# Channel attention: where in a round the reciprocal, its transfers and the finishing stand

### What does this kernel compute?

```python
def _L1_xattn_ref(qkv, y):          # qkv: normalised x, y: ctx_2048, both (32, 64, 256)
    q = qkv.reshape(bs * 16, 4, length)
    k = v = y.reshape(bs * 16, 4, -1)
    weight = jnp.einsum('bct,bcs->bts', q * scale, k * scale)
    weight = softmax(weight, axis=-1)
    a = jnp.einsum('bts,bcs->bct', weight, v)
    return a.reshape(bs, -1, length)

x = x + _L1_xattn_ref(_layernorm(x), ctx_2048)
x = x + _L1_ffn_ref(_layernorm(x), ...)      # mixture of experts
```

### What does the change do?

The reciprocal of a tile's sums is taken behind the first negation that follows a tile's last slot instead of behind the one after 4 slots, and one tile further back: `tile - 3` at slot 0 of a tile where it was `tile - 2` at slot 4, so half a round later. The statistics of a finished tile change places with it and go from slot 0 to slot 4. In SyncE's loop the reciprocal's transfer to DRAM and the two loads behind it are issued one round later than they were; the store stands at the head of the round, the loads three transfers of queries earlier in their round than before. GpSimd finishes a tile one round later. No operation is added or taken away, and no buffer changes.

```diff
         for n in range(TILES + 3):
             if 0 <= 2 * n - 1 < CH_HALVES:
                 load_max(2 * n - 1)
+            if 0 <= n - 3 < TILES:
+                store_inverse(n - 3)
             stage(2 * n - 1)
@@
             if n + 2 < TILES:
                 load_q(sp, n + 2, range(5, 9))
-            if 0 <= n - 2 < TILES:
-                store_inverse(n - 2)
+            if 0 <= n - 3 < TILES:
+                load_out(n - 3)
             if n + 2 < TILES:
                 load_q(sp, n + 2, range(9, CH_KEYROWS))
-            if 0 <= n - 2 < TILES:
-                load_out(n - 2)
@@ vector_step
-            if t % CH_SETS == CH_HALF and tile >= 2:
-                invert(dve, tile - 2)
-            if t % CH_SETS == 0 and SUBS <= tile < TILES:
+            if t % CH_SETS == 0 and tile >= 3:
+                invert(dve, tile - 3)
+            if t % CH_SETS == CH_HALF and tile >= SUBS:
                 measured(dve, tile - SUBS)
@@ gpsimd
-            if 0 <= tile - 2 < TILES:
-                finish(pool, tile - 2)
+            if 0 <= tile - 3 < TILES:
+                finish(pool, tile - 3)
```

### What does the profiler show before the change?

The page is one execution under the profiler, slowest core; times in us unless marked ns, Lnnn a source line. Parts: engine busy times, 40 slices in busy tenths (PEclk is TensorE's granted clock), DMA queues, the critical chain, the costliest instruction groups (busy, mean ns, idle before and its releaser), DMA issues.

```text
span 1904.8 us, 43494 instructions
## 1 busy us (share of the span) xinstructions
PE 1715.1 (90%) x15835; PEld 1014.5 (53%) x15896; DVE 1477.7 (78%) x2884; ACT 1025.8 (54%) x2056; POOL 718.4 (38%) x965
## 2 busy tenths in 40 slices
PE   5999999889999999979968986788778989999998
PEld 2666665556777777755544552222222456656555
DVE  5776666789989899848977889899999478666654
ACT  3656565355555555534336765788889433333222
POOL 4645321378767677512335453444531000000000
PEclk9999999999999999989988997999999999999999
DMA  9601110000000000000001212333321023222121
GB/s 257 175 24 51 30 41 2 7 18 20 15 12 11 12 5 6 2 9 1 1 1 40 58 36 60 86 94 92 98 73 44 16 84 98 76 74 67 57 84 50
DMA packets 87644, 94.62 MB, mean 50 GB/s; under 512 B 17568, under 2 KB 63264, under 8 KB 87456
## 3 DMA queue, kind: packets, MB, share of 16 engines
q1 hardware_dynamic: 83712, 87.76, 16.0%
q10 hardware_dynamic: 2976, 2.32, 0.5%
q0 software_dynamic: 768, 2.10, 0.4%
HBM read 78.51 MB, written 10.22 MB: 47 GB/s over the span
## 4 chain that ended last, share of the span: by engine, by line
PE 22%; DVE 14%; issue 6%; DMA 6%; POOL 3%; SPq 3%; ACT 1%; DVEq 0%; POOLq 0%; ACTq 0%
PE ps L292 18%; DVE arena L1655 6%; DMA ch_out<-arena 2%; POOL arena L1203 2%; SPq L1479 1%; DMA arena<-ch_inverse 1%; DMA ch_inverse<-arena 1%; PE ps L1923 1%; DMA arena<-ch_out 1%; PE ps L1616 1%; PE ps L1920 1%; DVE arena L2504 1%; DVE arena L2500 0%; DVE arena L1257 0%; DVE arena L2016 0%
## 5 line engine op out<-in xcount | busy, mean ns | idle before, releaser
L292 PE MATMUL ps<-arena 128*128 128x512 f16 (+6 forms) x6403 | 1083.5, 322 | 48.9 <-POOL arena L1203 11.1
L292 PEld LDWEIGHTS ps<-arena 128*128 128x128 f16 (+1 forms) x6464 | 601.3, 99 | 429.1 <-issue 30.4
L1641 ACT ACTIVATE arena<-ps 128x512 f32<-128x512 f32 x512 | 269.5, 597 | 73.9 <-PE ps L1565 70.5
L1655 DVE TENSOR_REDUCE arena<-ps 128x4 f32<-128x1024 f32 x256 | 292.6, 1211 | 3.7 <-PE ps L1558 3.3
L1616 PE MATMUL ps<-arena 128*32 128x256 f32 x2048 | 166.7, 399 | 0.2 <-ACT arena L1650 0.2
L2494 DVE TENSOR_TENSOR arena<-ps,arena 128x512 f32<-128x512 f32 x96 | 66.1, 688 | 127.5 <-ACT arena L2386 108.5
L1558 PE MATMUL ps<-arena 31*128 31x256 f16 x1024 | 103.7, 284 | 66.0 <-DVE arena L1655 62.0
L2386 ACT ACTIVATE arena<-ps 128x512 f32<-128x512 f32 x96 | 57.1, 596 | 179.2 <-PE ps L292 178.9
L1558 PEld LDWEIGHTS ps<-arena 31*128 31x128 f16 x1024 | 29.3, 93 | 173.7 <-DVE arena L1655 143.1
L1565 PE MATMUL ps<-arena 32*128 32x256 f16 x1024 | 117.8, 279 | 0.0
L1107 POOL TENSOR_TENSOR arena<-arena 128x512 f32<-128x512 f32 x96 | 98.7, 1042 | 46.2 <-DVE arena L232 44.8
(11 more groups left out here) (205 smaller groups left out, 2982.0 us busy)
## 6 DMA issues: line engine op xcount, KB each, us to landing
arena<-moe_cw SPq DMA_DIRECT2D x64, 192.0 KB, 2.8
arena<-moe_cw SPq DMA_DIRECT2D x64, 128.0 KB, 2.9
arena<-in_L_ffn_gate_up_proj SPq DMA_DIRECT2D x16, 384.0 KB, 3.4
ch_out<-arena SPq DMA_DIRECT2D x32, 128.0 KB
arena<-moe_cw SPq DMA_DIRECT2D x64, 64.0 KB, 2.7
ch_keys<-arena SPq DMA_DIRECT2D x48, 64.0 KB, 2.0
arena<-ch_keys SPq DMA_DIRECT2D x64, 48.0 KB
arena<-arena SPq DMA_DIRECT2D x192, 16.0 KB
```

What stands on the lines that cost most here:

```text
L292: last = nc.tensor.matmul(out, a, b, start=start and n == 0, stop=stop and n == len(pairs) - 1, skip_group_check=not group)
L1641: nc.scalar.activation(pT[:, b % 3, g], ps[:, T[n % len(T)], :].rearrange("p (u t) -> p u t", u=KD), ACT.Exp, scale=CH_SCALE).then_inc(s_e ...
L1655: nc.vector.tensor_reduce(m[:, half % 2, 2 * half_pair:2 * half_pair + 2, j, :], ps[:, bank(user):bank(user) + 2, :].rearrange("p g (u s) ...
```

### How long did it take before?

| what | value |
|---|---|
| time, median of 3 runs | 1905.09 us (1902.85 to 1906.1) |
| profiled execution: time, span | 1906.64 us, 1904.8 us |
| granted TensorE clock over the span | 0.973 |
| TensorE busy | 1715.1 us (90%) |
| VectorE busy | 1477.7 us (78%) |
| ScalarE busy | 1025.8 us (54%) |
| GpSimd busy | 718.4 us (38%) |
| `L1655` VectorE maximum over the keys, x256 | 292.6 us busy, mean 1211 ns, 3.7 us idle before them |
| `L1662` VectorE reciprocal, x16 | median 553 ns |

### What was expected?

VectorE was taken to bound the stage, with waits set by a ring: 1905.1 us less 17.1 us of waits for sums is 1888.0, with about 0.8 us given back for TensorE 1888.8 us, range 1885.5 to 1893.5.

### What happened to the run time?

Faster: a run takes 0.94% less time than it did.

The changed kernel takes 1886.69 us (median of 4 runs, 1881.96 to 1887.25) where the kernel before takes 1903.97 us (median of 4 runs, 1901.67 to 1906.1). The ratio is 0.9906 with a 95% interval of 0.9892 to 0.992: 17.3 us less by the medians. The prediction was 1888.8 us with a range of 1885.5 to 1893.5.

The account below looks back on a forecast made before the run.

Parts of the forecast that it names:

- The sum: Whole kernel: 1905.1 us less 17.1 us of VectorE's waits for sums is 1888.0; about 0.8 us given back makes 1888.8.
- the slack of the reciprocal: On VectorE the reciprocal would stand a whole round, 19.3 us, behind the round's start, with sums landing about 10 us in.
- the store's new place: SyncE issues the reciprocal's store at the next round's head, with no mid-round wait and its landing hidden; not priced separately.
- the loads' new place: In SyncE's queue, the load of the result no longer waits for the store's landing; no size given.
- the waits come from a ring: Reciprocal, store, spread load, GpSimd's finishing and value setting, SyncE's loads set when sums come; VectorE waits 17.1 us.
- a whole round between the sums' load and the reciprocal leaves VectorE no wait: With the reciprocal 19.3 us behind the round's start, VectorE should have no wait left there; 17.1 us would go.
- strongest way to the other side: SyncE's queue late with negated maxima, TensorE waits 2 us in each of 11 rounds: 1910 us; slower had chance 0.03.
- the swap of the statistics: On VectorE, reciprocal and statistics swap places; the work was taken as the same, with no cost or gain priced.
- the phase in the round: GpSimd still finishes about 2 us into the next round, so the sums land about 10 us into it.

### Why was the prediction right, and which of its steps were not?

**The sum was right.** The profile of before showed that VectorE had to wait 17.1 us for the channel sums ahead of ten reciprocals, that it waited for little else in the channel attention, and that without such waits a tile takes it 19.3 us. All of these waits went, 0.9 us came back as waits for TensorE's scores (1.6 to 2.5 us, forecast about 0.8), and the kernel fell from 1903.97 to 1886.69 us, ratio 0.9906 (0.9892 to 0.992), where 1888.8 us was forecast. About 1 us of the difference is the base: the sum began from 1905.1 us, the median of three runs, and the median of four is 1903.97. That the number came out is in part luck: the slack of the reciprocal and the store's new place, on which the prediction counted, did not bring it by themselves, as the steps below show; the loads' new place, which it did not price, had to come with them.

**The main cause.** SyncE's in-order queue and GpSimd form a cycle of their own. The queue loads the spread reciprocals, GpSimd finishes a tile with them and only then sets the next values, the queue's load of values waits for that, and behind it stand the store of a half, the load of the sums and the negated maxima. Before, a round of this cycle took 20.75 us, VectorE's own work 19.27 us a tile. After, the queue's round measured 19.09 us over eight tiles, so the cycle no longer held VectorE back (the queue, which had been behind, gained a little on it). In the eight rounds measured that is 13.3 us (166.0 - 152.75); ahead of them lay VectorE's first and longest wait for the sums, 4.9 us, which is gone too. The runs show that the length of this cycle decides, by cutting or keeping it. With GpSimd alone finishing a tile one round later on the kernel before, the queue no longer waited for GpSimd and the kernel took 1888.86 us instead of 1902.41. With everything one round later but the transfers at their old places the cycle kept its length and the kernel took 1900.76 us; one swap on GpSimd in that kernel, the values set ahead of the finishing, cut the cycle and gave 1884.69 us. In the table "everything one round later" means VectorE's and GpSimd's parts as in the changed kernel, and the reciprocals' store and the loads of the result in the changed kernel's round:

| kernel | queue's round, us | time, us | ratio to the kernel before |
|---|---|---|---|
| before | 20.75 | 1902 to 1904 | 1 |
| everything one round later, transfers at their old places | 20.75 | 1900.76 | 0.9991 (0.9973 to 1.0009) |
| everything one round later, transfers at their old places, the second half's maxima sent 2.9 us earlier | 20.57 | 1899.53 | 0.9984 (0.997 to 0.9998) |
| everything one round later, only the reciprocals' store at the head of the round | 20.07 | 1896.34 | 0.9961 (0.995 to 0.9972) |
| changed, but VectorE's reciprocal and statistics at their old places | 20.46 | 1896.08 | 0.9962 (0.9946 to 0.9979) |
| everything one round later, transfers at their old places, GpSimd sets the values ahead of finishing | 19.06 | 1884.69 | 0.9902 (0.9881 to 0.9923) |
| before, only GpSimd's finishing one round later | 19.23 | 1888.86 | 0.9919 (0.9888 to 0.9951) |
| changed | 19.09 | 1886.69 | 0.9906 (0.9892 to 0.992) |

(The rounds are means of eight, read from the load of the result in SyncE's timeline of one execution each, which took up to 4.5 us more or 4.0 us less than the median beside it.) The last three rounds are all at or under VectorE's 19.27 us, and the intervals of these kernels overlap. Among the others the times fall with the rounds (the first three kernels lie within 0.2% by the ratios), with one exception: with VectorE's part at its old places the round was 20.46 us but the time no longer than with 20.07. There it was not GpSimd that held the queue (1.5 us of waits for it from 1240 to 1420 us) but VectorE (18.1 us), which itself waited for the finishing. So a long round of the queue is the sign of this cycle only where the queue waits for GpSimd.

**Wrong: "the waits come from a ring" that begins at the reciprocal.** The prediction led the ring from the reciprocal over its store. The trace of before already had it otherwise: the reciprocal began at 1321.95 us, its store was issued at 1327.32, when the queue came to it, and did not wait for it. VectorE was a passenger and hardly a link: from 1240 to 1420 us the queue waited 3.4 us in all for its negations and 27.5 us for GpSimd. The chain that the profile infers does run through this reciprocal and a reduction behind it to the load of the negated maxima, issued at 1323.30 us; but that load stood right behind five query loads (1320.34 us, 2.91 us), and the negation that it sends had begun at 1320.50. The test is the kernel with everything one round later and the transfers at their old places: the reciprocal had a round of slack and the queue's round stayed at 20.75 us. So it was the queue's cycle and not, as the prediction began, VectorE that bounded this stage before.

**Wrong: that a whole round between the sums' load and the reciprocal leaves VectorE no wait.** It leaves none for the sums, but the wait turns up elsewhere. With everything one round later and the transfers at their old places there was no wait for the sums and 15.5 us of waits for scores, because the negated maxima left the same late queue 4.2 us after VectorE had made them; the time was 1900.76 us. That is the mechanism of the prediction's strongest way to the other side (a queue late with the maxima). It did not strike the changed kernel but the variants that kept the long cycle, with up to 2.7 us a wait and 15.5 us in all, where the prediction had put 2 us on each of 11 rounds. The maxima did not stand behind the half's store and five query loads only since the change, as the prediction had it: SyncE's loop has them in that order before, too.

**Left out of the sum: the loads of the result ahead of three query loads.** The prediction named the store's new place as what opens the ring, and that alone was worth about 4 us by the medians (1900.76 to 1896.34) and 6 us by the ratios to the kernel before (0.9991 to 0.9961). The loads' new place brought the rest, 1896.34 to 1886.69 us. The split holds for this order of the two steps; the loads' place without the store's was not run. With the loads at their new place GpSimd's data is fetched while the three query loads (1.74 us) are issued, instead of after them. The Trainium skill says in "DMA: Bandwidth & Descriptors", section "Anatomy of one DMA — SWDGE (gpsimd) path", which describes transfers that GpSimd issues, that a semaphore wait of a DMA is served on the issuing sequencer ahead of dispatch. The trace agrees for SyncE's queue: the half's store, the load of the sums, the query loads and the maxima behind the load of values went out late together with it, with 27.5 us of waits at the load of values before and 4.4 after.

**Left out: what the swap of the statistics is for.** The prediction took it as neutral. With VectorE's part alone put back to its old order the kernel took 1896.08 us, ratio 0.9962 (0.9946 to 0.9979): VectorE waited 3.3 us for the sums and 7.8 us for GpSimd to finish the tile whose statistics it wanted. Statistics at slot 4 take that wait away.

**Right: the phase in the round.** GpSimd was expected to finish about 2 us into the next round and the sums to land about 10 us into it. In the changed kernel the finishing ended at 1303.1 us (its add began at 1302.36 and took 0.72), 1.7 us after the negation at 1301.41, and the load of the sums was issued 8.4 us after that negation; with the 2.2 to 2.4 us that most of such loads took before, it lands by estimate 10.6 to 10.8 us after it.

What stays open: no line of the profile ties TensorE's scores directly to the landing of the maxima; it is inferred from the times of issue and from the run in which their load was moved and the wait changed halves. And 1.6 us of the gain in span fell behind the channel attention: from the last negation to the end of the span are 432.1 us before and 430.5 us after. The six other kernels have 429.5 to 434.1 us there, so this is no more than their scatter, and no cause is shown for it.

### What carries over to other kernels?

When a fast engine waits for a DMA that an in-order queue issues, first measure the round of that queue against the engine's own work per tile: if the queue's round is longer, more slack for the one operation that waits only moves the wait to the next thing taken from the queue. Look for the cycle (queue waits for an engine, which waits for a transfer from the same queue) and shorten that: cut a link that the data does not need, as finishing ahead of setting the values here, or put independent issues between a transfer and the wait for its effect. If a consumer is moved a round later, move what reads its result as well, or a new wait takes the place of the old one.

### What did the runs show of the hardware that was not expected?

Issues of small transfers are not free in a queue: each query load took SyncE about 0.58 us to issue (three in 1.74 us, five in 2.90 us), and three of them put behind a load that another engine waits for, instead of ahead of it, took 1.8 us a round out of the stretch from the load of the sums to the load of the result (9.6 to 7.8 us), while taking the reciprocals' store and the wait for its landing out of that stretch gave 0.6 us (10.2 to 9.6 us). And one reordering on GpSimd, two operations of 0.73 us behind four copies of 0.66 us in all, took 16 us off the kernel (1900.76 to 1884.69 us; by the ratios 0.9991 to 0.9902, 17 us), because it took the landing of a transfer and the finishing out of the cycle.
